# Ten unread bf16 products in GATv2's wait for scores, and window stores behind the gather table's

## The chip, the cores and the metric

The kernel runs on one core of a Trainium2 chip. The metric is the device time of one execution in microseconds (us), the median of several runs.

## The reference

A graph of 3125 nodes and 53125 directed edges (sorted by destination, self-loops included) goes through five graph layers with 128 features: two GATConv layers (4 heads), a GCN layer, a GATv2 layer with graph norm, and an attention layer with 8 heads; each is preceded by a layer norm with ReLU and added to x. Every one of the softmax layers has the same form. For GATv2, cut to what matters:

```
xl = (x @ Wl + bl).reshape(n, HEADS, C)
xr = (x @ Wr + br).reshape(n, HEADS, C)
ee = (eattr @ We).reshape(-1, HEADS, C)
msg = xl[src_a] + xr[dst_a] + ee
score = jnp.einsum('ehc,hc->eh', jax.nn.leaky_relu(msg, NEG_SLOPE), att)
smax = jax.ops.segment_max(score, dst_a, num_segments=n)
ex = jnp.exp(score - smax[dst_a])
denom = jax.ops.segment_sum(ex, dst_a, num_segments=n)
alpha = ex / (denom[dst_a] + 1e-16)
out = jax.ops.segment_sum(alpha[:, :, None] * xl[src_a], dst_a, num_segments=n)
```

## The kernel before

The edges are padded to 416 tiles of 128 edges, and 16 tiles make a group, so each layer has 26 groups (`GROUPS`), 16 tiles each (`GT`), worked in quarters of 4 tiles (`QT`). Everything is written by hand for the five engines: each engine has its own program, and semaphores (`Signal`, with `.at(layer, n)`) tie them together. An engine's instructions run in the order in which they are written, so a wait holds back all that stands behind it on that engine or queue. There are two versions of the layers, `NARROW` and `WIDE`; the data of this case run the narrow one, in which a quarter's edges end in a window of 42 nodes.

Ahead of a layer, PE makes the projected node rows (`table`), ACT copies them into `node_rows` (L1175), and SP stores them in parts of three rows per partition into the DRAM table that is gathered from (`store_tables`, L504, nine parts in GAT1 and GAT2). DVE splits the destination scores of those two layers into three bf16 parts (`split_windows`, L1552 to L1555), once for the first 12 rows per partition and once for the other 13, and SP stores each of the two (L507) into `window_table`. POOL may start its gathers only when all stores of the gather table have landed (`gathers`, L678): one indirect DMA per tile, 416 in a layer, into a ring of two groups, so that a gather for a group waits until the messages of the group two before it are made. SP's window loads (`load_windows`) wait for the window stores.

In a softmax layer each engine goes over the groups with `each_group`: `body(gr, before)` works on the scores of one group and on the sums of the one before. On PE, in GATv2, a body is: `edge_features` for the four quarters t (L845, fp32, eight instructions a quarter), with `aggregate(before, 0)` behind t = 2 and `aggregate(before, 1)` behind t = 3; then `turn_scores` (L887), which waits for the last of DVE's 16 score steps; `turn_ends` (L893, L894), which waits for DVE's scans; `aggregate(before, 2)`; `turn_carry` (L899 to L901), which waits for DVE's `next_first_max` (L1762); `aggregate(before, 3)`; `turn_weights` (L914 to L921). An `aggregate` is eight L871 instructions (messages by one-hot, 42 columns) and eight L875 (weights by one-hot).

DVE makes the messages of quarters 0 and 1 of the group before (L1635), then the score steps add, leaky, times and sum (L1673, L1676, L1680, L1692) of four quarters, the scans, and the carry rows; between these it adds the finished sums to the accumulators (`accumulate`, L1655 and L1657), each as soon as PE's `aggregate` for it is done. ACT makes the messages of quarters 2 and 3 (L1214) and the exponentials. In GATv2 the one-hots were kept by the GCN layer (`kept`), so that PE does not transpose them, and the PSUM bank `b_oht`, which takes those transposes in other layers, is not written in this one. `start_pen` is a bf16 tile with the penalties for DVE's scans, made once at the beginning; `ident_b` is the bf16 identity.

Of the kernel before, what the change touches and what calls it, by code (L numbers as in the profile page):

```python
# [37 lines left out]
P = 128  # L38
# [23 lines left out]
GAT1, GAT2, GCN, GATV2, ATTN = range(5)  # L62
# [26 lines left out]
SPLIT = 12  # L89
# [54 lines left out]
def build(nc, x_in, src_idx, dst_tile, tile_edges, quarter_edges, dst_chunk, edge_attr, edge_attr_t,  # L144
          edge_weight, weights, w_edge, vectors, bias_rows, consts, out):
    with ExitStack() as ctx:
        def sb(name, shape, dt=F32):
            return ctx.enter_context(nc.sbuf_tensor(name, shape, dt))
# [4 lines left out]
        def dram(name, shape):  # L153
# [4 lines left out]
        wtab = {p: nc.dram_tensor(f"window_table{p}", (TROWS, WINF[p]), BF16 if p in (GAT1, GAT2) else F32,  # L158
                                  kind="Internal").ap() for p in WINF}
# [19 lines left out]
        wsplit = sb("window_parts", [P, NI, WP], BF16)  # L179
        wsrest = sb("window_rest", [P, NI, 4])  # L180
        iota_b = sb("iota", [P, P], BF16)
        ident_b = sb("identity", [P, P], BF16)
# [9 lines left out]
        start_pen = sb("start_pen", [P, ACOL], BF16)  # L192
# [88 lines left out]
        b_oht, b_feat, b_keys, b_small, b_sum0, b_sum1, b_e, b_w = psum  # L281
# [43 lines left out]
        NARROW = Path(QT, NARROW_NODES, signal("accumulated_narrow", {**per_group(10), GCN: 8 * GROUPS}), 10, 8)  # L325
# [24 lines left out]
        win_split = signal("window_parts_made", {GAT1: 2, GAT2: 2})  # L350
# [119 lines left out]
        def _(sp):  # L470
# [24 lines left out]
            def layers(path):  # L495
                W, added = path.nodes, path.added

                def rows_in_dram(table, i0, i1):
                    return table[0:NPAD, :].rearrange("(p i) f -> p i f", i=NI)[:, i0:i1, :]

                def store_tables(q):

                    def store(to, rows):
                        sp.dma_start(to, rows).then_inc(tab_stored.sem, 16)  # L504

                    def store_windows(to, rows):
                        sp.dma_start(to, rows).then_inc(win_stored.sem, 16)  # L507

                    def store_query(b):
                        sp.wait_ge(q_split.sem, q_split.at(ATTN, b + 1))  # L510
                        sp.dma_start(rows_in_dram(qtab, batch(b)[0], batch(b)[-1] + 1),
                                     q_parts[b % 4][:, 0:len(batch(b)), :, :].rearrange("p i s f -> p i (s f)")).then_inc(
                            q_out[b % 4].sem, 16)

                    if q in (GAT1, GAT2):
                        for t in range(PARTS[q]):
                            i0, i1 = part(q, t)[0], part(q, t)[-1] + 1
                            sp.wait_ge(tab_made.sem, tab_made.at(q, t + 1))
                            store(rows_in_dram(gtab[q], i0, i1), hrow[:, i0:i1, 0:ROWF[q]])
                            if i1 == SPLIT:  # L520
                                sp.wait_ge(win_split.sem, win_split.at(q, 1))
                                store_windows(rows_in_dram(wtab[q], 0, SPLIT), wsplit[:, 0:SPLIT, :])
                        sp.wait_ge(win_split.sem, win_split.at(q, 2))
                        store_windows(rows_in_dram(wtab[q], SPLIT, NI), wsplit[:, SPLIT:NI, :])
                        return
                    for b in range(NB):
                        i0, i1 = batch(b)[0], batch(b)[-1] + 1
                        if q == GCN:
                            sp.wait_ge(hn_made.sem, hn_made.at(q, b + 1))
                        else:  # L530
                            sp.wait_ge(tab_made.sem, tab_made.at(q, parts_of(q, b)[-1] + 1))
                        if q == ATTN:
                            store(rows_in_dram(gtab[q], i0, i1), kv_rows[:, i0:i1, :])
                        else:
                            store(rows_in_dram(gtab[q], i0, i1), hrow[:, i0:i1, 0:P])
                        if q == GATV2:
                            store_windows(rows_in_dram(wtab[q], i0, i1), xr_rows[:, i0:i1, :])
                    for b in range(NB if q == ATTN else 0):
                        if path is NARROW:
                            store_query(b)  # L540
                        else:
                            sp.wait_ge(q_made.sem, q_made.at(ATTN, b + 1))
                            store_windows(rows_in_dram(wtab[q], batch(b)[0], batch(b)[-1] + 1), q_rows[:, rows_of(b), :])
# [212 lines left out]
        def _(pe):  # L756
            mm, tr = nc.tensor.matmul, nc.tensor.transpose

            def wt(n):
                return wts[:, n, :]  # L760
# [4 lines left out]
            for n, w in ((0, W_1T), (1, W_2T)):  # L765
                mm(b_e[:, 8 * n:8 * n + 8], wt(w), gat_cols[:, n, :], start=True, stop=True).then_inc(gat_mm, 1)

            def turn_hidden(q, b):

                pe.wait_ge(hn_made.sem, hn_made.at(q, b + 1))  # L770
                if some(b - 1):
                    pe.wait_ge(ht_made.sem, ht_made.at(q, b - 1))
                for j, i in enumerate(batch(b)):
                    last = tr(b_turn[b % 2][:, j * P:(j + 1) * P], hn[:, i % HN[q], :], ident)
                last.then_inc(hn_turned.sem, 1)
# [4 lines left out]
            def layers(path):  # L780
# [16 lines left out]
                def softmax_pass(q):  # L797
# [57 lines left out]
                    def aggregate(gr, u):  # L855

                        made, n = messages_of(q, gr.g, u)
                        pe.wait_ge(made.sem, made.at(q, n))
                        if u == 0:
                            pe.wait_ge(wm_made.sem, wm_made.at(q, gr.g + 1))  # L860
                        if kept(path, q):
                            pe.wait_ge(bare_in[gr.par].sem, bare_in[gr.par].at(q, gr.half * 16 + 16))
                        else:
                            pe.wait_ge(oh_widened.sem, oh_widened.at(q, gr.g * 4 + u + 1))
                        ones = [oh_sums[:, gr.par * GT + QT * u + j, :] if kept(path, q) else
                                oh_wide[:, u % 2, j * P:j * P + W] for j in range(QT)]

                        if some(sums_free(path, u, gr.g, path.softmax_adds)):
                            pe.wait_ge(added.sem, added.at(q, sums_free(path, u, gr.g, path.softmax_adds)))
                        for j in range(QT):  # L870
                            mm(sums_of(path, u, j, ZR)[0], msg[:, u % 2, j, :], ones[j],  # L871
                               start=j == 0 or path is WIDE, stop=j == QT - 1 or path is WIDE)
                        for j in range(QT):
                            k = QT * u + j
                            last = mm(sums_of(path, u, j, ZR)[1], wm[:, gr.par, k, :], ones[j],  # L875
                                      start=j == 0 or path is WIDE, stop=j == QT - 1 or path is WIDE)
                        last.then_inc(agg_mm.sem, 1)

                    def turn_scores(gr):
                        if q in (GAT1, GAT2):  # L880
                            pe.wait_ge(score_out.sem, score_out.at(q, gr.g + 1))
                        else:
                            pe.wait_ge(score_step.sem, score_step.at(q, (gr.g + 1) * NSTEP[q]))
                            if some(gr.g * 2):
                                pe.wait_ge(resc_copied.sem, resc_copied.at(q, gr.g * 2))
                        pe.sem_inc(waited, 1)
                        tr(p_chunk[0:TH, :], s_sb[:, 0:TH], ident).then_inc(chunk_in.sem, 1)  # L887
# [36 lines left out]
                    def body(gr, before):  # L924

                        if not kept(path, q):
                            turn_one_hot(gr, 0)
                        for t in range(4):
                            if t < 3 and not kept(path, q):
                                turn_one_hot(gr, t + 1)  # L930
                            edge_features(gr, t)
                            if before is not None and t == (1 if q == ATTN else 2):
                                aggregate(before, 0)
                            if before is not None and t == 3:
                                aggregate(before, 1)
                        turn_scores(gr)
                        turn_ends(gr)
                        if before is not None:
                            aggregate(before, 2)
                        turn_carry(gr)  # L940
                        if before is not None:
                            aggregate(before, 3)
                        turn_weights(gr)
# [1181 lines left out]
```

## Time and profile before

| | |
|---|---|
| median of 3 runs | 3033.7 us (3030.38 to 3036.88) |
| profiled execution | 3028.11 us |
| its span, first to last instruction | 3026.3 us |
| mean granted clock of TensorE | 0.55 |
| PE busy | 2155.6 us (71%) |
| DVE busy | 1567.1 us (52%) |
| ACT busy | 673.3 us (22%) |
| POOL busy | 2070.2 us (68%) |
| DMA, mean over the span | 94 GB/s |

The profile shows one execution. Line numbers (L678) are those of the kernel before. A granted clock of 1.00 is 2.4 GHz and one of 0.50 is 1.2 GHz; a value between them is the mean of a stretch that has both. PEld is the weight load, which runs beside PE's products. "SPq" is a DMA's issue in SP's queue. What stands behind "<-" in brackets is what ended the engine's idle time. The layers lie about here in the span: GAT1 45 to 600 us, GAT2 641 to 1180, GCN 1230 to 1750, GATv2 1803 to 2380, attention 2469 to the end.

### The profile page before, as it was taken

The page shows a single profiled execution, that of the slowest core. Times are in us where ns is not written, and L with a number is a line of the kernel's source. Part 1 is how long each engine was busy: PE and PEld are TensorE (multiplying, and loading weights), DVE is VectorE, ACT ScalarE, POOL GpSimd, SP SyncE. Part 2 cuts the span into 40 slices and gives each one's busy share as a digit, 9 for nine tenths or more (in the row PEclk, how much of TensorE's full clock was granted, in tenths as well). Part 3 has the DMA queues.
Part 4 walks back from the last instruction along what each step waited for, and adds up shares of the span by engine and source line. Part 5 has one row for each costly group of instructions (what it writes and reads, how often), then busy time and mean ns, then how long its engine had stood idle before and what let it go on. Part 6 is the DMA issues. An engine that isn't in the chain of part 4 may idle for free. (4 is left out here: it accounts for less than half of the span.)

```text
span 3026.3 us, 57383 instructions
## 1 busy us (share of the span) xinstructions
PE 2155.6 (71%) x15313; PEld 1861.1 (61%) x15313; DVE 1567.1 (52%) x4901; ACT 673.3 (22%) x2153; POOL 2070.2 (68%) x2142
## 2 busy tenths in 40 slices
PE   2777787747778776677777765777776647666767
PEld 2666666636666665566666655666676536556656
DVE  5444444434444445222212258777777467776775
ACT  3212222122122211222222222443434430000000
POOL 3777777467777775677777737777777157777772
PEclk7555555555555555555555566666666575555555
DMA  3222222122222221444444423443433045555552
GB/s 119 55 55 54 54 55 54 34 52 54 54 55 54 54 55 24 120 123 124 122 118 120 117 85 108 113 119 110 117 112 113 8 163 158 151 157 156 153 153 70
DMA packets 189880, 285.33 MB, mean 94 GB/s; under 512 B 78814, under 2 KB 117341, under 8 KB 189548
## 3 DMA queue, kind: packets, MB, share of 16 engines
q0 software_dynamic: 73216, 165.41, 21.4%
q1 hardware_dynamic: 101196, 96.69, 10.6%
q10 hardware_dynamic: 15392, 22.38, 2.3%
q8 instruction: 27, 0.44, 0.1%
q14 instruction: 49, 0.40, 0.0%
HBM read 245.88 MB, written 38.38 MB: 94 GB/s over the span
## 5 line engine op out<-in xcount | busy, mean ns | idle before, releaser
L678 POOL DMA_INDIRECT gathered_rows<-gather_table,src_index x2080 | 1992.9, 958 | 721.0 <-issue 616.1
L871 PE MATMUL bank<-one_hot,messages 128*128 128x42 f32 x3328 | 756.6, 404 | 27.9 <-DVE messages L1635 11.7
L871 PEld LDWEIGHTS bank<-one_hot,messages 128*128 128x128 f32 x3328 | 704.3, 313 | 73.0 <-DVE acc L1655 38.9
L875 PE MATMUL bank<-one_hot,weights_and_max 128*9 128x42 f32 x3328 | 291.4, 262 | 0.0
L1240 ACT ACTIVATE chunk_weights<-diff 64x129 f32<-64x129 f32 (+1 forms) x104 | 32.5, 312 | 1092.7 <-DVE diff L1781 1092.7
L887 PE MATMUL bank<-constants,scores 128*64 128x128 f32 (+1 forms) x104 | 42.3, 407 | 324.0 <-DVE scores L1692 209.9
L1704 DVE TENSOR_TENSOR scores_sum<-bank,gathered_rows 128x64 f32<-128x64 f32 x52 | 13.3, 256 | 467.8 <-DMA gathered_rows<-gather_table,src_index 463.1
L977 PEld LDWEIGHTS bank<-one_hot,gathered_rows 128*128 128x128 f32 x832 | 185.9, 328 | 113.3 <-issue 82.7
L1635 DVE TENSOR_TENSOR messages<-gathered_rows,bank 128x512 f32<-128x512 f32 x364 | 236.6, 674 | 26.1 <-ACT weights_and_max L1244 24.9
L977 PE MATMUL bank<-one_hot,gathered_rows 128*128 128x42 f32 x832 | 198.0, 418 | 72.7 <-DMA gathered_rows<-gather_table,src_index 66.2
L875 PEld LDWEIGHTS bank<-one_hot,weights_and_max 128*9 128x9 f32 x3328 | 210.0, 123 | 32.8
L887 PEld LDWEIGHTS bank<-constants,scores 128*64 128x64 f32 (+1 forms) x104 | 14.8, 142 | 340.4 <-issue 340.4
L1860 DVE TENSOR_TENSOR acc<-acc,bank 128x42 f32 x104 | 20.7, 199 | 391.1 <-PE bank L983 391.1
L1214 ACT ACTIVATE messages<-gathered_rows,weights_and_max 128x32 f32<-128x32 f32 x832 | 179.2, 306 | 136.9 <-PE bank L875 136.9
L1692 DVE TENSOR_REDUCE scores<-edge_features 128x16 f32<-128x512 f32 (+1 forms) x208 | 178.7, 870 | 0.9
L1655 DVE TENSOR_TENSOR acc<-acc,bank 128x42 f32 x416 | 80.4, 193 | 187.7 <-PE bank L875 182.9
L962 PE MATMUL bank<-constants,one_hot 128*42 128x128 f32 x416 | 107.9, 415 | 72.4 <-DVE one_hot L1606 49.5
L810 PE MATMUL bank<-identity,one_hot 128*42 128x128 bf16 x832 | 116.9, 307 | 56.6 <-DVE one_hot L1606 56.6
L1276 ACT ACTIVATE edge_features<-bank 42x512 f32<-42x512 f32 x104 | 61.4, 590 | 414.1 <-PE bank L962 414.1
L1196 ACT ACTIVATE one_hot_t<-bank 42x512 bf16<-42x512 bf16 x208 | 122.0, 587 | 115.5 <-PE bank L810 113.2
L1186 ACT ACTIVATE one_hot<-one_hot 128x168 f32<-128x168 bf16 x208 | 70.3, 339 | 256.6 <-PE bank L875 230.8
L841 PEld LDWEIGHTS bank<-window_rows,one_hot_t 42*128 42x128 bf16 x2496 | 81.9, 102 | 72.8 <-issue 55.3
(218 smaller groups left out, 3109.9 us busy)
## 6 DMA issues: line engine op xcount, KB each, us to landing
gathered_rows<-gather_table,src_index POOLq DMA_INDIRECT x2080
one_hot<-one_hots_kept SPq DMA_DIRECT2D x52, 336.0 KB
edge_attr_ring<-in_edge_attr_dram SPq DMA_DIRECT2D x26, 512.0 KB, 3.7
one_hot_t<-one_hots_t_kept_bf SPq DMA_DIRECT2D x312, 42.0 KB
one_hots_t_kept<-edge_features ACTq DMA_DIRECT2D x104, 84.0 KB
one_hots_kept<-one_hot ACTq DMA_DIRECT2D x26, 336.0 KB, 2.5
one_hot_t<-in_edge_attr_t_dram SPq DMA_DIRECT2D x52, 128.0 KB, 2.8
edge_attr_ring<-in_edge_attr_t_dram SPq DMA_DIRECT2D x52, 128.0 KB, 2.7
```

Source lines behind the costliest of these rows:

```text
L678: g.indirect_dma_start(vring[:, par * GT + k, 0:ROWF[q]], None, gtab[q][:, :], bass.IndirectOffsetOnAxis(ap=idx_all[:, gr * GT + k:gr * GT ...
L810: last = tr(p_oht[q][t % 2][0:W, j * P:(j + 1) * P], oh[:, gr.par * GT + 4 * t + j, 0:W], ident_b[:, :])
L841: last = mm(p_score[:, 4 * k:4 * k + 4], ohT_b[:W, t % 2, e], win_b[:W, gr.par * GT + n, 4 * part:4 * part + 4], start=part == 0, stop=par ...
L871: mm(sums_of(path, u, j, ZR)[0], msg[:, u % 2, j, :], ones[j], start=j == 0 or path is WIDE, stop=j == QT - 1 or path is WIDE)
L875: last = mm(sums_of(path, u, j, ZR)[1], wm[:, gr.par, k, :], ones[j], start=j == 0 or path is WIDE, stop=j == QT - 1 or path is WIDE)
L962: last = tr((b_oht, b_feat)[u % 2][0:W, j * P:(j + 1) * P], oh_sums[:, gr.par * GT + QT * u + j, :], ident)
L977: mm(sums_of(path, u, j, ED)[0], vring[:, gr.par * GT + QT * u + j, 0:D], oh_gcn[:, u % 2, j * P:j * P + W], start=j == 0 or path is WIDE, ...
L1196: func(ohT_b[:W, t % 2, :] if q in (GAT1, GAT2) else turned(path, q, t)[:W, :], p_oht[q][t % 2][:W, :], ACT.Copy).then_inc(oh_copied.sem, 1)
L1214: last = func(msg[:, u % 2, j, c], vring[:, gr.par * GT + k, c], ACT.Identity, scale=wm[:, gr.par, k, h:h + 1])
L1635: v.tensor_tensor(o, rows, w, ALU.mult).then_inc(msg_made.sem, 1)
L1655: v.tensor_tensor(aw, aw, sa, ALU.add).then_inc(added.sem, 1)
L1692: last = v.tensor_reduce(s_sb[:, 0:TH].rearrange("p (h k) -> p k h", k=GT)[:, QT * t:QT * (t + 1), :], parts, AX_X, ALU.add)
```

## The change

There are two edits. In `store_tables` the store of the first 12 split rows, which stood in the loop behind the table part that ends with row 12, with its wait for DVE, now stands behind the loop, ahead of the store of the other 13. On PE a function `keep_clock(bank, n)` is new; in the narrow path of GATv2 each body calls it with the bank `b_oht` and n = 10, behind the loop over the quarters and ahead of `turn_scores`. It issues ten bf16 products of the identity with 512 columns of `start_pen` into that bank; nothing waits for them, and nothing reads the bank.

```diff
                             store(rows_in_dram(gtab[q], i0, i1), hrow[:, i0:i1, 0:ROWF[q]])
-                            if i1 == SPLIT:
-                                sp.wait_ge(win_split.sem, win_split.at(q, 1))
-                                store_windows(rows_in_dram(wtab[q], 0, SPLIT), wsplit[:, 0:SPLIT, :])
+                        sp.wait_ge(win_split.sem, win_split.at(q, 1))
+                        store_windows(rows_in_dram(wtab[q], 0, SPLIT), wsplit[:, 0:SPLIT, :])
                         sp.wait_ge(win_split.sem, win_split.at(q, 2))
...
+            def keep_clock(bank, n):
+
+                for _ in range(n):
+                    mm(bank[:, :], ident_b[:, :], start_pen[:, 0:4 * P], start=True, stop=True)
...
+                        if q == GATV2 and path is NARROW:
+                            keep_clock(b_oht, 10)
                         turn_scores(gr)
```

SP's queue at the stores of GAT1, before (`gather_table` is the table that is gathered from, `window_table` that of the split rows):

```order
L504 DMA gather_table<-node_rows 128x3x132 x4
L507 DMA window_table<-window_parts 128x144
L504 DMA gather_table<-node_rows 128x3x132 x4
L504 DMA gather_table<-node_rows 128x132
L507 DMA window_table<-window_parts 128x156
```

and now:

```order
L504 DMA gather_table<-node_rows 128x3x132 x8
L504 DMA gather_table<-node_rows 128x132
L507 DMA window_table<-window_parts 128x144
L507 DMA window_table<-window_parts 128x156
```

The first window store has moved behind five table stores; in GAT2 the order is the same.

PE in a GATv2 group, from the last quarter's features to the sums of quarter 2, before (an fp32 product stands here once and is two instructions in the profile):

```order
L845 MATMUL bank<-window_rows,edge_attr_ring 128x128 x4
L871 MATMUL bank<-one_hot,messages 128x42 x4
L875 MATMUL bank<-one_hot,weights_and_max 9x42 x4
L887 MATMUL bank<-constants,scores 64x128
L893 MATMUL bank<-constants,running_max 1x64
L894 MATMUL bank<-constants,tile_max 1x64
L871 MATMUL bank<-one_hot,messages 128x42 x4
```

and now, with the changed kernel's line numbers:

```order
L849 MATMUL bank<-window_rows,edge_attr_ring 128x128 x4
L875 MATMUL bank<-one_hot,messages 128x42 x4
L879 MATMUL bank<-one_hot,weights_and_max 9x42 x4
L770 MATMUL bank<-start_pen,identity 128x512 x10
L891 MATMUL bank<-constants,scores 64x128
L897 MATMUL bank<-constants,running_max 1x64
L898 MATMUL bank<-constants,tile_max 1x64
L875 MATMUL bank<-one_hot,messages 128x42 x4
```

The ten products are all that is new on PE; what stood behind them keeps its order.

## Rows read from the trace of the kernel before

**Rows 1.** Windows by stage: busy us of PE, PEld, DVE, ACT, POOL, granted clock, DMA.
```profile
50.00:600.00 550.00, 412.63 (x3646) 354.48 (x3647) 253.99 (x956) 113.13 (x313) 399.43 (x415) 0.50 0.23 51
1760.00:2300.00 540.00, 376.94 (x2517) 342.77 (x2517) 415.49 (x1082) 195.99 (x877) 379.97 (x389) 0.67 0.39 112
```

**Rows 2.** The gathers' line, 1790 to 2370 us (GATv2): durations, idle time before.
```profile
L678 POOL DMA_INDIRECT gathered_rows<-gather_table,src_index x416: 938/944/1449, 1802.9 to 2346.9; - x139
...
  issue: 119.3, 391
  DVE messages L1635: 22.5, 24
```

**Rows 3.** Timeline of one GATv2 group: start us, us, engine, line [idle before].
```profile
2053.31 3.78 PE L845 MATMUL bank<-window_rows,one_hot_t 128*128 128x128 f32 x16
...
2061.21 0.98 PE L871 MATMUL bank<-one_hot,messages 128*128 128x42 f32 x8
...
2062.12 0.47 PE L875 MATMUL bank<-one_hot,weights_and_max 128*9 128x42 f32 x8
...
2066.28 0.40 PE L887 MATMUL bank<-constants,scores 128*64 128x128 f32 x1 [3.68 <-DVE scores L1692]
...
2068.26 1.93 PE L871 MATMUL bank<-one_hot,messages 128*128 128x42 f32 x8
...
2070.10 0.21 DVE L1762 TENSOR_TENSOR next_first_max<-first_max,cont_pen 1x60 f32<-1x60 f32 x1
...
2070.78 0.21 PE L899 MATMUL bank<-constants,carry_shifted 1*64 1x1 f32 x1
...
2071.03 1.94 PE L871 MATMUL bank<-one_hot,messages 128*128 128x42 f32 x8
...
2074.41 3.78 PE L845 MATMUL bank<-window_rows,one_hot_t 128*128 128x128 f32 x16
```

**Rows 4.** Waits of PE, 1790 to 2370 us: us in total, times, longest.
```profile
PE bank L887 <- DVE scores L1692: 114.3, 26, 6.3
```

**Rows 5.** Windows of PE in short slices: PE busy (instructions), granted clock.
```profile
2066.00:2066.50 0.50, 0.22 (x1) 0.54 0.46 115
2104.00:2105.00 1.00, 0.19 (x5) 1.00 0.62 186
2107.00:2108.00 1.00, 0.00 (x0) 0.50 0.28 66
```

**Rows 6.** Timeline of PE between 612 and 640 us: fp32 at 2.4 GHz, bf16 at 1.2.
```profile
627.85 0.27 PE L1013 MATMUL bank<-constants,acc 128*128 128x128 f32 x1
...
636.51 1.01 PE L810 MATMUL bank<-identity,one_hot 128*42 128x128 bf16 x8 [2.48 <-DVE one_hot L1606]
```

**Rows 7.** Timeline at the start of GAT2: table stores and first gather.
```profile
633.60 0.75 ACT L1175 ACTIVATE node_rows<-bank 128x408 f32<-128x408 f32 x2 [0.18 <-PE bank L793]
...
634.22 0.36 SPq L507 DMA_DIRECT2D window_table<-window_parts  x1
...
634.62 2.67 SPq L504 DMA_DIRECT2D gather_table<-node_rows  x5
...
641.04 0.99 POOL L678 DMA_INDIRECT gathered_rows<-gather_table,src_index  x1 [7.14 <-DMA gather_table<-node_rows]
```

**Rows 8.** The gathers' line, 600 to 1200 us (GAT2): idle time before, who waited.
```profile
  issue: 126.5, 415
...
  DVE scores_sum L1704: 244.2, 26
```

**Rows 9.** Timeline at the start of GAT1.
```profile
37.28 2.71 SPq L504 DMA_DIRECT2D gather_table<-node_rows  x5
...
38.53 0.69 ACT L1175 ACTIVATE node_rows<-bank 128x408 f32<-128x408 f32 x2 [0.35 <-PE bank L793]
...
43.62 3.62 DVE L1471 TENSOR_TENSOR end_pen_reversed<-acc 128x3328 bf16<-128x3328 int32 x1
...
44.50 3.70 POOL L678 DMA_INDIRECT gathered_rows<-gather_table,src_index  x1 [44.06 <-DMA gather_table<-node_rows]
```

## The prediction

> **What bounds the kernel now.** I read the stages first, as windows of busy time with the granted clock [rows 1]. In the first GAT layer (50 to 600 us) TensorE is busy 413 of 550 us and its clock is 0.50, the 1.2 GHz level; in GATv2 (1760 to 2300 us) it is 0.67, a mix of the two levels. Neither PE nor DVE is full anywhere, so I went on to the engine whose work comes in equal steps: POOL, which issues 416 row gathers in each layer. In GATv2 they take 944 ns each (median), with about 0.30 us between two [rows 2]: 119.3 us of issue time over 391 gaps. A group has 16 of them, so 16 x 1.25 = 20.0 us. Besides, POOL waited 22.5 us in 24 waits for DVE's messages there. So the gathers bound the GAT and GCN layers, and GATv2 is bound a little above them: the group of the timeline lasts from 2053.31 to 2074.41, 21.1 us [rows 3], and 22.5 us over the stage is all that a faster chain can win before the gathers bound it too.
>
> Then I followed one GATv2 group [rows 3]. After `aggregate(before, 1)` (L871, L875) PE has nothing until DVE has the scores: L875 ends at 2062.59, `turn_scores` (L887) starts at 2066.28 after 3.68 us of idle time. Over the 26 groups that wait is 114.3 us, 4.4 a group, 6.3 at most [rows 4]. Behind it PE sets the pace: the eight L871 take 1.93 us, where the same eight took 0.98 before the gap; the second such set starts at 2071.03, the next group's features only at 2074.41, and DVE waits on both. The clock slices [rows 5] say why: the clock is 2.4 GHz when PE stops and falls to 1.2 while it is idle, at 2066.04 in this group (the slice from 2066.0 still shows 0.54), 3.5 us after the last product. In a later group PE stops at 2104.19 and the clock falls at 2107.0, 2.8 us after. It comes back only in the next group's L845 products.
>
> **Part 1: ten products in the gap.** They are issued after `aggregate(before, 1)` and ahead of `turn_scores`, wait for nothing, write a bank that the kept path leaves unused, and signal nobody. Their price: eight bf16 products of 128 columns at 1.2 GHz take 1.01 us [rows 6], of which I take some 0.3 as the last one's own length, so 0.7/7 = 0.10 us from one to the next for 128 columns, 0.4 for 512, 0.43 at most. At 2.4 GHz half, 0.21. Rows 5 show 2.4 GHz when PE stops, so ten take 2.1 us and end 1.5 us before the scores in this group, 2.3 in the mean one (4.4 - 2.1). They cost nothing; their cover is this idle time.
>
> What they bring: the clock falls later. No row shows a product of this form in the gap. Rows 5 put the fall 2.8 to 3.5 us after the last product; if that stays so, the new one is 0.5 to 2 us behind the start of L887 (2.3 or 1.5 us of idle time taken off). The lower end is no change at all, the upper end one in which it holds through the second half of the group (a rival below). What then runs at 2.4 GHz, by its place on the path:
> - L887, in nearly all groups: it takes 0.40 us now [rows 3], and a lone fp32 product of its width at 2.4 GHz takes 0.27 [rows 6]. 0.13 us each, x25 = 3.2 us (the first of the 26 groups has no group before it).
> - L893 and L894, between L887 and the next L871, in about half of the groups: half the width, 0.07 us, x12 = 0.8 us.
> - `aggregate(before, 2)`, L871 and L875, starting 1.98 us behind L887. It would lose over 1 us, but behind it L899 needs DVE's next_first_max, which ends at 2070.31, 0.47 us ahead of L899's start; I leave half of that to the signal between the engines. So only 0.22 us is to be had, and I expect it in a quarter of the groups: 6 x 0.22 = 1.3 us.
> - `aggregate(before, 3)` and all behind it start 4.7 us behind L887 and stay at 1.2 GHz.
>
> Sum 5.3 us; ends 0 (fall unmoved) and 25 x (0.13 + 0.07 + 0.22) = 10.5 us. All of it shortens the group, since POOL still waits. What becomes late next is L871 of `aggregate(before, 3)`, which still takes 1.94 us.
>
> The rows speak against more than that: in the first layer PE is busy three quarters of the time at 1.2 GHz throughout [rows 1], and in the group it works from 2068.26 on without a gap of note and has 3.78 us L845 products at the low clock behind that [rows 3]. The Trainium skill, page "TensorE: Matmul & The Clock Gate", section "Why this matters for your kernels", says that gaps between bursts of matmuls put the engine back on the half clock and that continuous work keeps it on the full one. By that rule the filled gap would hold the clock through the whole group, which is the first rival below; the rows just named disagree.
>
> **Part 2: the window stores behind the table stores.** Only layers GAT1 and GAT2 have them. SP's queue held five table stores behind the wait for DVE's split rows. In GAT2 [rows 7] the last node rows are made at 634.35 (ACT, 633.60 + 0.75), but SP is held until 634.22, issues the window store, and then the five table stores one after another until 637.29; at 0.53 us each the last starts at 634.62 + 4 x 0.53 = 636.75. The first gather starts at 641.04, after 7.14 us of idle time. After the change four of the five go out as their rows come, and the last at about 634.5: 2.25 us earlier. Its landing took 4.3 us behind a burst; with less in front of it it may take 3, so the gain is 2.2 to 3.6 us; I take 2.8, nearer to the issue time, which is certain. It goes through the layer whole: over it POOL waits for nothing but its own issue (126.5 us over 415 gaps) and this table, and DVE's scores wait for the gathered rows in all 26 groups, 244.2 us [rows 8]. The two window stores now come last, at about 635 and 635.5; nothing of PE's work on them is on the path while the scores wait for rows.
>
> In GAT1 [rows 9] the last rows are made at 39.22 (38.53 + 0.69) and the last store starts at 37.28 + 4 x 0.54 = 39.45: 0.2 us to win. Even that is lost: the first gather, started at 44.50, takes 3.70 us where later ones take 0.94, and ends 1 us behind DVE's penalty operation of 3.62 us (43.62 to 47.24), one of several back to back. Starting it a little earlier does not end it earlier. 0, with 1.3 us (one gather) as the upper end. No loss end: the same DMAs go out, none later than before except the window stores.
>
> **Sum.** 5.3 + 2.8 + 0 = 8.1 us. The profiled execution took 3028.1 us (span 3026.3), which gives 3020.0. It lies 5.6 us below the median of the runs shown, 3033.7, and the prediction is for the median: 3033.7 - 8.1 = 3025.6.
>
> **The rivals.**
> - *The clock holds.* The fill bridges the gap and the whole group runs at 2.4 GHz. Then the chain beats the gathers, POOL's wait of 22.5 us goes [rows 2] and the gathers bound GATv2: 3033.7 - 2.8 - 22.5 = 3008.4. For: the fall comes while PE is idle. Against: rows 1 and the dense low-clock stretch of rows 3. Chance 0.08. Between this and the forecast lies a case in which the 0.22 us and some of `aggregate(before, 3)` come in most groups: 12 us for part 1, 3019. Chance 0.10.
> - *Nothing moves in GATv2.* The clock falls as before, or what PE gains DVE waits for elsewhere: 3033.7 - 2.8 = 3030.9. For: only 0.42 us a group can be had at all. Chance 0.20.
> - *The fill is late (slower).* If the products run at 1.2 GHz, or each pays its weight load in the open, `turn_scores` queues behind them. At 0.53 us each (0.43 and the 0.10 of a 128 column pass) they take 5.3 us against a gap of 4.4: 0.9 us on the path of every group, x26 = 23 us, 3033.7 - 2.8 + 23 = 3054. It decides from 0.37 us a product in the shortest gaps and 0.44 in the mean one. For: nothing has waited in this gap before. Against: rows 5 show 2.4 GHz at its start, and weight loads lie beside products in every row. Chance 0.04.
> - The forecast: 0.58.
>
> **The numbers.** 0.2% is 6.1 us, about what a measurement of this kernel can tell from no change (its three runs spread over 6.5 us). The forecast's own range is 3020 to 3030, so about three quarters of its 0.58 is faster by more than that; with the two stronger cases that makes 0.63 faster, 0.05 slower (the late fill and a bit of spread), 0.32 the same. The range for 8 in 10 reaches from the middle case less a little, 3016, to the case without a gain in GATv2 plus some spread, 3033.
>
> **What the profile after would show.** Right: in GATv2, ten products of about 0.21 us spacing in each gap; idle time ahead of `turn_scores` 1.5 to 2.7 us; the fall of the clock behind its start; group period 20.8 instead of 21.0 in the mean; POOL still waiting for DVE's messages, some 17 us; first gather of GAT2 2.8 us earlier behind its last node rows. Wrong: a spacing of 0.4 us or more, or no idle time ahead of `turn_scores` (the late fill); a granted clock near 1.00 in GATv2 with POOL's wait gone (the clock holds); a fall still ahead of `turn_scores` (nothing moves); the first gather as late as before behind the last node rows (part 2 fails).

## The result, and the profile after

The changed kernel takes 3021.4 us (median of 5 runs, 3017.0 to 3024.7), the kernel before 3033.5 in the same session: the ratio is 0.9961 [0.9951, 0.9972], 12 us less. The forecast was 3025.6 in a range from 3016 to 3033. The profiled execution took 3017.0 us, with a span of 3015.2 against 3026.3, so 11.1 us of span are to be found. The added function moves later lines down by four (L871 is now L875, L887 is L891); DVE's message line is now L1641, and the gathers' L677.

The first view is the timeline of PE over a GATv2 group, to hold against [rows 3]: start and length in us, engine, line and operation, and in brackets the idle time before it and what ended it. L891 is `turn_scores`, L897 is `turn_ends`, L903 is `turn_carry`, L875 and L879 are an `aggregate`.

```profile
1929.34 0.98 PE L875 MATMUL bank<-one_hot,messages 128*128 128x42 f32 x8
1930.26 0.47 PE L879 MATMUL bank<-one_hot,weights_and_max 128*9 128x42 f32 x8
1930.89 2.10 PE L770 MATMUL bank<-start_pen,identity 128*128 128x512 bf16 x9 [0.16 <-issue]
1934.37 0.27 PE L891 MATMUL bank<-constants,scores 128*64 128x128 f32 x1 [1.38 <-DVE scores L1698]
1935.89 0.21 PE L897 MATMUL bank<-constants,running_max 64*1 64x64 f32 x1 [1.25 <-DVE tile_max L1728]
...
1936.23 1.08 PE L875 MATMUL bank<-one_hot,messages 128*128 128x42 f32 x8
1937.24 0.47 PE L879 MATMUL bank<-one_hot,weights_and_max 128*9 128x42 f32 x8
1938.32 0.18 PE L903 MATMUL bank<-constants,carry_shifted 1*64 1x1 f32 x1 [0.60 <-DVE next_first_max L1768]
...
1938.66 1.93 PE L875 MATMUL bank<-one_hot,messages 128*128 128x42 f32 x8
```

The ten products (nine of their records are in the trace) take 2.10 us and leave 1.38 us idle. L891 takes 0.27 us. The first L875 set behind it takes 1.08 where [rows 3] have 1.93, and the second is unchanged at 1.93. L903 starts 3.95 us behind L891; before it was 4.50. The same stretch in slices of a us shows where the clock (the column behind the count) falls, as [rows 5] did for the kernel before:

```profile
1935.00:1936.00 1.00, 0.10 (x2) 1.00 0.23 66
1936.00:1937.00 1.00, 0.93 (x9) 1.00 0.18 49
1937.00:1938.00 1.00, 0.72 (x11) 0.84 0.05 16
1938.00:1939.00 1.00, 0.63 (x5) 0.50 0.24 66
```

It falls 3.3 us behind the start of `turn_scores`, while PE is at work, and not ahead of it. Waits over the stage (us, times, longest), beside [rows 4] and [rows 2]:

```profile
PE bank L891 <- DVE scores L1698: 50.2, 26, 2.6
...
POOL gathered_rows L677 <- DVE messages L1641: 13.7, 18, 1.3
```

And the start of GAT2, beside [rows 7]:

```profile
629.99 2.67 SPq L504 DMA_DIRECT2D gather_table<-node_rows  x4
...
631.20 0.75 ACT L1181 ACTIVATE node_rows<-bank 128x408 f32<-128x408 f32 x2 [0.18 <-PE bank L797]
...
633.18 1.17 SPq L507 DMA_DIRECT2D window_table<-window_parts  x2
...
635.16 1.04 POOL L677 DMA_INDIRECT gathered_rows<-gather_table,src_index  x1 [2.29 <-DMA gather_table<-node_rows]
```

Four table stores are out as their rows come, the window stores are last, and the first gather starts 3.21 us behind the last node rows (631.95), where it was 6.69.

By these landmarks the 11.1 us are: 0 up to GAT1's last gather (574.66 before, 574.67 after); 5.9 at GAT2's first gather (641.04, 635.16); 6.5 from GATv2's second gather to its last (542.7, 536.3); the rest, 1.2 back, is spread over the other stages. Of the 5.9 us, 2.4 aren't the work of the stores: the last node rows themselves came 59.7 us behind GAT1's last gather before and 57.3 after. So the stores bring 3.5 us there.

### The profile page after: what moved, and what is told of

It reads as the page before. It is cut to its first block and busy times, and to the rows that moved or that the text cites. A ratio compares the mean times of both kernels' runs of the same rounds, so it can differ in the third digit from the quotient of the medians.

```text
span 3015.2 us, 57877 instructions
## 1 busy us (share of the span) xinstructions
PE 2197.9 (73%) x15547; PEld 1875.1 (62%) x15573; DVE 1565.9 (52%) x4901; ACT 673.8 (22%) x2153; POOL 2074.6 (69%) x2142
## 5 line engine op out<-in xcount | busy, mean ns | idle before, releaser
L677 POOL DMA_INDIRECT gathered_rows<-gather_table,src_index x2080 | 1997.8, 960 | 706.8 <-issue 616.8
L875 PE MATMUL bank<-one_hot,messages 128*128 128x42 f32 x3328 | 746.4, 400 | 29.8 <-DVE messages L1641 11.7
L875 PEld LDWEIGHTS bank<-one_hot,messages 128*128 128x128 f32 x3328 | 694.9, 309 | 74.7 <-DVE acc L1661 38.9
L879 PE MATMUL bank<-one_hot,weights_and_max 128*9 128x42 f32 x3328 | 290.2, 261 | 0.0
L1641 DVE TENSOR_TENSOR messages<-gathered_rows,bank 128x512 f32<-128x512 f32 x364 | 236.6, 673 | 26.1 <-ACT weights_and_max L1250 24.1
L891 PE MATMUL bank<-constants,scores 128*64 128x128 f32 (+1 forms) x104 | 39.3, 378 | 263.0 <-DVE scores L1698 147.4
L879 PEld LDWEIGHTS bank<-one_hot,weights_and_max 128*9 128x9 f32 x3328 | 209.0, 122 | 32.5
L891 PEld LDWEIGHTS bank<-constants,scores 128*64 128x64 f32 (+1 forms) x104 | 14.3, 138 | 288.4 <-issue 288.4
```

What stands on the lines that cost most here:

```text
L677: g.indirect_dma_start(vring[:, par * GT + k, 0:ROWF[q]], None, gtab[q][:, :], bass.IndirectOffsetOnAxis(ap=idx_all[:, gr * GT + k:gr * GT ...
L1641: v.tensor_tensor(o, rows, w, ALU.mult).then_inc(msg_made.sem, 1)
```

## The experiments

Theory A: the products bring their gain by moving the fall of the clock past `turn_scores`, and the stores bring theirs at the start of GAT2, each independent of the other. Rival B: the gain of GATv2 is a matter of chance or of the stores, and the fill as such does little. Behind these stood a second question, how many products are best and whether what counts is that the gap is filled or with how much. "Group" below is the mean time between two starts of `turn_scores`, without the first; it is 20.98 us before and 20.70 with ten products.

**The products alone** (the window stores as before):

```diff
+                            if i1 == SPLIT:
+                                sp.wait_ge(win_split.sem, win_split.at(q, 1))
+                                store_windows(rows_in_dram(wtab[q], 0, SPLIT), wsplit[:, 0:SPLIT, :])
-                        sp.wait_ge(win_split.sem, win_split.at(q, 1))
-                        store_windows(rows_in_dram(wtab[q], 0, SPLIT), wsplit[:, 0:SPLIT, :])
```

> Only the ten products, stores as before. Theory A (the products move the clock's fall behind turn_scores and shorten the GATv2 group): the gathers of GATv2 last 536 us from second to last as in the changed kernel (543 before), the time is 6 to 8 us under the kernel before. Rival B (most of the 12 us came from the stores and from the start of GAT2): 0 to 3 us under it. Either way GAT2's first gather starts over 6 us behind its last node rows, as before.

Measured: 3027.0 us, 0.9976 [0.9967, 0.9985]. The group is 20.70, GATv2's gathers span 536.1 us, as with both edits. At the start of GAT2 SP's queue is in the order of before, and it is 7.7 us from the last node rows (633.27) to the first gather, 1.0 more than in the kernel before:

```profile
634.51 0.36 SPq L507 DMA_DIRECT2D window_table<-window_parts  x1
...
634.91 2.67 SPq L504 DMA_DIRECT2D gather_table<-node_rows  x5
...
640.99 0.99 POOL L678 DMA_INDIRECT gathered_rows<-gather_table,src_index  x1 [6.80 <-DMA gather_table<-node_rows]
```

The last node rows came 57.3 us behind GAT1's last gather, with the stores as before. That places the 2.4 us of the result outside the store edit.

**The stores alone** (the kernel before with only the edit of the stores):

> Only the stores, no products. Theory A: first gather of GAT2 about 3.2 us behind its last node rows instead of 6.7, GATv2's gathers 543 us as before, time 3 to 4 us under the kernel before, or up to 6 if the node rows of GAT2 themselves come 2.4 us earlier again, as they did in the changed kernel's profile. Rival B: 8 to 12 us under it. If the 2.4 us belong to the chance position of the clock in that stretch, this profile shows another value.

Measured: 3028.8 us, 0.9984 [0.9975, 0.9993]. The group is 20.97, so GATv2 is untouched (gathers 542.3 us). In GAT2:

```profile
631.18 2.68 SPq L504 DMA_DIRECT2D gather_table<-node_rows  x4
...
634.37 1.17 SPq L507 DMA_DIRECT2D window_table<-window_parts  x2
...
636.23 1.15 POOL L677 DMA_INDIRECT gathered_rows<-gather_table,src_index  x1 [2.18 <-DMA gather_table<-node_rows]
```

3.10 us from the last rows (633.13) to the first gather. The two edits alone give 0.24% and 0.16%, together 0.40% against the 0.39% of the change. Each has an interval of about 0.1% to either side; within that they add up.

**Sixteen products** (`keep_clock(b_oht, 10)` becomes 16):

> Both edits, 16 products instead of 10: 16 x 0.216 = 3.5 us, about as long as the shortest gap. Theory A: the fall moves another 1.3 us back, so that aggregate(before, 2) is at 2.4 GHz in every group and aggregate(before, 3) in part of them; group period 20.5 us instead of 20.66, GATv2 5 to 6 us shorter than with ten. Rival: only the gap matters, ten already fill it as far as it counts; same time as with ten, or 1 to 3 us longer for late scores.

Measured: 3015.5 us, 0.9943 [0.9929, 0.9956]. By its ratio that is better than the changed kernel (0.9961 [0.9951, 0.9972]), though the two intervals just meet; GATv2's gathers span 531.5 us instead of 536.3. From the fifth group on every group is alike, at 20.48 us:

```profile
2012.32 3.40 PE L770 MATMUL bank<-start_pen,identity 128*128 128x512 bf16 x15 [0.16 <-issue]
2016.87 0.27 PE L891 MATMUL bank<-constants,scores 128*64 128x128 f32 x1 [1.14 <-DVE scores L1698]
...
2020.87 0.16 PE L903 MATMUL bank<-constants,carry_shifted 1*64 1x1 f32 x1 [0.65 <-DVE next_first_max L1768]
...
2021.20 1.93 PE L875 MATMUL bank<-one_hot,messages 128*128 128x42 f32 x8
```

The clock falls 4.2 us behind `turn_scores` in each of them, just behind L903, so that `aggregate(before, 2)` is always at 2.4 GHz and `aggregate(before, 3)` never. POOL's waits for DVE's messages are down to 7.1 us.

**Sixteen ahead and four behind `turn_scores`**:

```diff
-                            keep_clock(b_oht, 10)
+                            keep_clock(b_oht, 16)
                         turn_scores(gr)
+                        if q == GATV2 and path is NARROW:
+                            keep_clock(b_oht, 4)
```

> Both edits with 16 products ahead of turn_scores, and four more behind it, in PE's 1.25 us wait for DVE's scans (0.86 us at 2.4 GHz). Theory A: with 16 alone the group stands at 20.48 us and the clock falls 4.2 us behind turn_scores. The four keep it up for longer in part of the groups: group 20.40 to 20.48 us, 0 to 2 us under 16 alone (3015.5). If the clock holds through aggregate(before, 3) in all groups: 20.1 us, 10 us under 16 alone. If the four make turn_ends late: 1 to 3 us over.

Measured: 3014.7 us, 0.9944 [0.9931, 0.9958], no better than the sixteen alone. In an early group the clock held up to 6.5 us behind `turn_scores`, and the first three took 19.4, 19.0 and 19.4 us; soon they stand at 20.5 again, with the fall 4.2 us behind. Do the gathers hold them there? POOL's line from 1920 to 2300 us (count; busy us, mean ns; idle us), and from the view of that line over the whole of GATv2 what it waited for and who waited for it:

```profile
L677 POOL DMA_INDIRECT gathered_rows<-gather_table,src_index x297 | 289.8, 976 | 90.5 <-issue 90.5
...
  issue: 126.2, 414
...
  DVE messages L1643: 0.3, 1
who waited for it (us, times):
```

POOL hardly waits for anything but its own issue, and (289.8 + 90.5)/297 x 16 = 20.49 us a group. My 20.0 came from the median gather, 944 ns; the mean is 976, since one or two gathers of a group take 1.1 to 1.5 us. So POOL keeps the same pace as the chain. But it doesn't hold the chain: below the last line nothing stands, where [rows 8] name DVE for GAT2. No engine waits for gathered rows in GATv2, in this run as in the others; here the last rows of a quarter have landed at least 1.8 us before DVE adds them. And the long gathers stand at fixed places of the chain (with sixteen products they start 12.7 to 12.9 us behind `turn_scores` and end at 14.0 to 14.1), which speaks for a part of the 976 ns being set by the chain and not by POOL. What keeps the group at 20.48 us is open; that it is the gathers isn't shown.

**Five, thirteen, twenty and twenty-six products.** Five:

> Both edits, five products instead of ten: 1.08 us at 2.4 GHz. Theory A (the fall moves with the end of the products): it comes about 1 us later than in the kernel before in part of the groups, the group takes 20.9 us in the mean (20.70 with ten, 20.98 without), total gain 6 to 8 us. Rival (any fill of the gap works as well as ten): 20.7 us.

Measured: 3028.1 us, 0.9982 [0.9973, 0.9992]; group 20.87. In six of 25 groups the clock falls at `turn_scores` or ahead of it still. Thirteen and twenty, with the changed kernel once more beside them, against a kernel before that took 3029.1 us in that session:

> Both edits, 13 products (2.8 us at 2.4 GHz). If the gain grows evenly with the number of products between 10 (20.70 us a group) and 16 (20.50 us), 20.60 us and 3 us under the ten. If it comes in a step, because aggregate(before, 2) is the last thing to be had until the clock holds into aggregate(before, 3), 20.7 us and the same time as with ten; I lean to the step.

> Both edits, 20 products (4.3 us at 2.4 GHz). The gap in the groups of the run with 16 was 4.7 us, so 20 still fit there, with 0.3 us to spare: group 20.48 us as with 16, same time within 2 us. In a group whose gap is 3.5 us turn_scores comes 0.8 us late, once or twice. Rival: the longer hold reaches through aggregate(before, 3): 20.1 to 20.3 us, 4 to 10 us under 16.

> The changed kernel again, on the chip of the next two, for a direct comparison: 10 to 13 us under the kernel before. Group 20.7 us.

Measured: ten 3019.6 us, 0.9970 [0.9959, 0.9981], group 20.69; thirteen 3017.7 us, 0.9963 [0.9950, 0.9977], group 20.71; twenty 3012.7 us, 0.9951 [0.9937, 0.9965], group 20.44. The changed kernel's gain repeats, a little smaller (9.5 us). Thirteen are worth what ten are, and the step lies between thirteen and sixteen: with thirteen the fall wanders from 0.4 to 3.4 us behind `turn_scores`, as with ten. Twenty are better than ten (no run of the one overlaps with one of the other), and by the ratio no better than sixteen.

The step is one of the clock. The granted clock from 1800 to 2330 us is 0.66 before and 0.74 with ten products; with thirteen and with sixteen:

```profile
1800.00:2330.00 530.00, 440.21 (x2928) 0.74 0.42 116
1800.00:2330.00 530.00, 432.98 (x3032) 0.81 0.42 117
```

In each group behind the first there is one stretch at 2.4 GHz. It lasts 6.8 us in all groups of the kernel before, 10.2 us in all with ten and with thirteen, and 13.7 us in 23 of 25 with sixteen; with five it is 10.2 us in 19 groups and 6.8 in the six named above. So three more products than ten lengthen it nowhere, and six more nearly everywhere.

With twenty the last product ends where the scores are ready. The waits of the stage there:

```profile
PE bank L891 <- DVE scores L1698: 1.9, 1, 1.9
POOL gathered_rows L677 <- DVE messages L1641: 1.7, 4, 0.4
```

Twenty-six:

> Both edits, 26 products: 26 x 0.216 = 5.6 us at 2.4 GHz against a gap of 3.5 to 4.8. Theory A: turn_scores comes 0.8 to 2 us late in every group, which the later fall does not pay back in full: group 21.2 to 21.4 us, GATv2 5 to 11 us longer than before the change, total 1 to 8 us over the kernel before. Rival (the clock holds through the group, so lateness is paid back and the gathers bound it): group 20.1 us, 20 us under.

Measured: 3047.4 us, 1.0044 [1.0030, 1.0057]; group 21.59. I had said 1 to 8 us over the kernel before, and it is 13.6: too low. The products are now on the path:

```profile
2048.41 5.56 PE L770 MATMUL bank<-start_pen,identity 128*128 128x512 bf16 x25 [0.16 <-issue]
2053.81 0.27 PE L891 MATMUL bank<-constants,scores 128*64 128x128 f32 x1
```

L891 has no idle time ahead of it. Twenty just fit, so six are too many: 6 x 0.21 = 1.3 us by which the group of twenty, 20.44, should grow, and it grows by 1.16. This is the late fill that stood among the rivals, reached by number and not by the length of one product.

**Narrow products.** Thirty-six of 32 rows and 32 columns, in place of ten:

```diff
-                    mm(bank[:, :], ident_b[:, :], start_pen[:, 0:4 * P], start=True, stop=True)
+                    mm(bank[0:32, 0:32], ident_b[:, 0:32], start_pen[:, 0:32], start=True, stop=True)
...
-                            keep_clock(b_oht, 10)
+                            keep_clock(b_oht, 36)
```

> Both edits, but 36 products of 32 columns from a 32-column weight tile in place of the ten of 512: TensorE has an instruction in flight through most of the same 2 us, with a ninth to a quarter of the columns. Theory A (what streams counts): the clock falls where it did before, GATv2 as long as in the kernel before, total gain that of the stores alone. Rival G (a gap without products is what lets the clock fall): the fall behind turn_scores as with the ten, total gain 12 us.

Measured: 3026.9 us, 0.9980 [0.9971, 0.9989]; group 20.99, that of before: what is left is the stores' gain. The run didn't settle its question, for the products were shorter than I took them to be, about 29 ns each (1.05 us for 36), so that the gap stayed open (the 29 ns hold the last one's own length; they start 25 ns apart):

```profile
2039.12 1.05 PE L770 MATMUL bank<-start_pen,identity 128*32 128x32 bf16 x36
2043.13 0.39 PE L891 MATMUL bank<-constants,scores 128*64 128x128 f32 x1 [2.95 <-DVE scores L1698]
```

Hence ninety-six of them, which take about the time of ten or twelve wide ones:

> Both edits, 96 products of 32 columns from a 32-column tile. The 36 of the run before took only 25 ns each, so they left most of the gap open; 96 take 2.4 us and leave a rest of the gap as long as the ten wide ones do, with 3072 columns instead of 5120. Rival G (only the open gap counts): fall behind turn_scores in every group, group 20.7 us, gain 12 us. Theory A with what streams as the cause: fall behind turn_scores in few groups, group 20.85 to 20.98 us, gain 4 to 7 us.

Measured: 3026.7 us (3016.7 to 3030.9), 0.9978 [0.9968, 0.9988]; group 20.75.

```profile
2034.31 2.55 PE L770 MATMUL bank<-start_pen,identity 128*32 128x32 bf16 x96
2038.39 0.27 PE L891 MATMUL bank<-constants,scores 128*64 128x128 f32 x1 [1.53 <-DVE scores L1698]
```

In the profiled execution the fall is behind `turn_scores` in 23 of 25 groups, with 10.2 us at 2.4 GHz as with ten wide products, and the group wins 0.23 us where those won 0.29. How much of a wide product's effect lies in the time it keeps PE busy and how much in its size stays open: ninety-six narrow ones have 3072 columns, and five wide ones, with 2560, moved the fall behind `turn_scores` in 19 groups. The median is another matter: it is that of the thirty-six, and the runs spread over 14 us, with the profiled one the fastest of nine. The granted clock of the whole execution is 0.562 to 0.564 in all nine, as with ten wide products and against 0.548 to 0.550 before, so the clock moved in all of them; where the time is lost again isn't shown.

## Why the prediction was right, and where it wasn't

**What bounds the kernel: the chain, as forecast; what was said of the gathers behind it was not.** GATv2 was bound by the chain, and a shorter chain shortened it. But "22.5 us over the stage is all that a faster chain can win" was too much: each of the 24 waits holds the 0.30 us of issue that would be there without it, 7.2 us in all, so POOL had 22.5 - 7.2 = 15 us to lose. The 20.0 us a group took the median gather; with the mean, 969 ns in the kernel before (403.2 us for 416), POOL's own pace is 16 x (0.969 + 0.305) = 20.4. Twenty products won 542.7 - 530.1 = 12.6 us by the profiles. That the gathers would bind next no run shows, for in none did an engine wait for their rows in GATv2. By POOL's pace the rival in which the clock holds would have been near 3016, not 3008.4.

**The price of the products: right.** 2.10 us for the ten (0.21 each) in idle time, with 1.3 to 2.6 us left where 1.5 to 2.7 were forecast.

**The fall of the clock: right in direction, too timid.** It was to be 0.5 to 2 us behind `turn_scores` and is 0.4 to 3.4. It had been 0 to 3 us ahead. My assumption that the distance from the last product to the fall stays at 2.8 to 3.5 us is the step that missed. It came from two groups; over all of them it was 1.8 to 3.5 us before, and with ten products it is 3.0 to 4.7. In the group shown the last product ends at 1932.99 and the clock falls near 1937.7.

**Part 1: the mechanism was right, one term of the sum was mis-sized.** It was L887 0.13 us x 25, L893 and L894 0.8 us, and 0.22 us of `aggregate(before, 2)` in a quarter of the groups, 5.3 in sum. L891 takes 0.27 in all 25 groups: right. From L891 to L903 it is 4.50 us before and, after, 4.4 in nine of 25 groups (the 0.12 of L891), 4.14 in two and about 3.95 in fourteen. There `aggregate(before, 2)` ran at 2.4 GHz, at least in part, and brought 0.4 us, not 0.22: the scans on DVE that L899 waits for came earlier by all that I had left to "the signal between the engines". Fourteen groups at 0.41 and two at a part of it, not six at 0.22, are 6 us instead of 1.3. With the 0.12 of all that makes 9 us on this stretch of the chain. The rest of the group, from L903 to the next L891, became longer, 16.55 us in the mean after 16.49, which takes 1.6 back; 6.5 came through to the gathers' span. So the term of `aggregate(before, 2)` was too small by more than four times, and part 1 came within 1.2 us of its 5.3 only because part of the surplus was lost again. `aggregate(before, 3)` stayed at 1.93 us, as forecast.

**Part 2: right, with the size at the upper end.** The store went out 2.2 us earlier behind the last node rows (2.25 forecast) and landed in 3.0 us instead of 4.3. The sum took 0.55 us of these 1.3, so 2.8 where 3.5 is measured; 3.6 in the run with the stores alone (6.69 to 3.10). GAT1 gave nothing, as forecast: its first gather started 1.5 us earlier (44.50, 42.96), the fourth 0.9 (56.06, 55.17), the last none (574.66, 574.67).

**The rest.** 3.5 and 6.5 are 10 us, against 8.1 forecast. The 2.4 us of earlier node rows ahead of GAT2 come on top in this profile and the other stages take 1.2 back; no part of the forecast had them, and that they come to only 1.2 us in sum is luck. From GAT1's last gather to the last node rows there are 59.7 us before, 57.3 after, 57.2 to 57.4 in five of the experiments' kernels (the one with the stores as before among them), 58.4 to 58.6 in five others and 61.0 with twenty-six products. The granted clock from 615 to 635 us differs in the same runs (0.82 before, 0.84 after, 0.75 with sixteen products) and doesn't follow the time. What decides it is open, and was not tried.

**The rivals.** *Nothing moves in GATv2* fell with the products alone. *The clock holds* fell too, and not for lack of filling: with twenty products PE waits for the scores in only one of 26 groups, and the clock still falls in each, 2.5 to 5.9 us behind it; idle time of 1.25 us ahead of L897 and 0.6 ahead of L903 remains there, and a group without any was not tried. The Trainium skill, page "TensorE: Matmul & The Clock Gate", section "Why this matters for your kernels", says that continuous work keeps the engine on its full clock. The traces agree for the gap that is closed, which moves the fall and speeds up what follows; they don't for the rest of the group, where PE works with hardly a gap from `aggregate(before, 3)` on and yet at 1.2 GHz (1.93 us for its L875, 3.78 for the next features with ten products): with sixteen the clock is back at 2027.9, 6.7 us behind the start of `aggregate(before, 3)`.

## What to carry to other kernels

A gap of a few us in front of a serial step can be filled with products that nobody reads, and what they brought here is the speed of the instructions just behind the gap: count these, and how many of them lie on a path that binds. Try several amounts, because the gain came in steps (none to speak of between ten and thirteen, then 0.2 us a group at sixteen, with a longer stretch at 2.4 GHz), and stop where the last product meets the data: six beyond cost more than all others had won. Before saying what a faster chain can win, compute the pace of the next engine from the mean of its instructions, with the issue time inside each wait left out; and before calling that engine the bound, look whether anyone waits for what it makes. And let table stores that the next layer's gathers wait for go ahead of those that it needs later.

## What the runs showed of the hardware

- Products of 32 columns start 25 ns apart (2.55 us for 96 with the last one's own length), those of 512 columns 0.216 us, at 2.4 GHz.
- The stretch at 2.4 GHz in a GATv2 group lasts 6.8 us without products, 10.2 with ten and thirteen, 13.7 in most groups with sixteen.
- With a steady group the clock falls at a fixed place: 4.2 us behind `turn_scores` with sixteen products, within 0.1 us in over 20 groups. With twenty and with twenty-six, groups come in cycles of three (20.2, 20.3, 20.9 us; 21.1, 22.4, 21.3), and with ten the fall wanders from 3.3 down to 0.5 us over 15 groups and jumps back.
- A gather in GATv2 takes 969 to 980 ns in the mean against a median of 944 to 947; in GAT2 the mean is 949 to 952. The one or two long ones of a group stand nearly always 10 to 15 us behind `turn_scores`; I didn't look for what lengthens them.
- The same last table store lands in 2.9 to 3.0 us alone (the changed kernel, the stores alone) and in 3.9 to 4.3 us as the last of five in a row (the products alone, the kernel before).
